# Routing the second expert layer tile by tile inside the attention, with rows scattered to fixed slots

## The diff under test

The second expert layer is routed as the first one is. Inside the attention each row tile is normalised one step earlier into `xio`, its second copy is made by ScalarE, its two experts are picked, ranked in PSUM and turned into slots, and GpSimd scatters both copies of the rows, with a code for the pair behind each row, to fixed regions of 2048 rows per expert in `x1_dram`. These regions are zeroed by 17 DMAs in the first graph layer. After the last tile, a count of tiles per expert gives two numbers for each of the 39 expert tiles, its expert and its place in `x1_dram`; TensorE spreads them into one row, and SyncE loads each tile contiguously at that place. GpSimd makes the pairs' indices from the codes and scatters results, three tiles behind. The store of the normalised rows, the choice for all tiles at once, the one-hot matrices, the table and the 39 gathers are gone. The diff, cut to its core:

```diff
# SyncE
+            def zero_piece(b):
+                sp.dma_start(x1_pieces[bass.ds(b, 1), :, :].rearrange("a p n -> (a p) n"), zeros[:, 0:8 * DX]).then_inc(s["x1_zeroed"], 16)
...
+            for b in range(NT // 2, NT):
+                zero_piece(b)
+            sp.dma_start(x1_tiled[L1 - 1], zeros[:, 0:DX]).then_inc(s["x1_zeroed"], 16)
...
-            def store_row(t, c):
-                half = c % 2
-                sp.wait_ge(s["ln_ready"], 2 * NT + t + 1)
-                sp.dma_start(xn1_tiled[bass.ds(t, 1), :, :].rearrange("a p n -> (a p) n"), xn_t[:, half, :]).then_inc(xn_out[half], 16)
...
+            def load_x1(t, v):
+                a = sp.value_load(et_row[0:1, bass.ds(t + P, 1)], min_val=0, max_val=L1 - 1)
+                sp.dma_start(xio[:, v, :], x1_tiled[bass.ds(a, 1), :, :].rearrange("a p d -> (a p) d")).then_inc(xg_in[v], 16)
...
+            def expert_loads1(t, c, i):
+                sp.wait_ge(m[1]["tr_done"], t + 1)
+                sp.wait_ge(m[1]["idx_ready"], t + 1)
+                load_x1(t + V, c % V)
...
# GpSimd
+            def pick(t, c, layer=0):
+                r, g, n = c % U, t + NT * layer, (E0, E1)[layer]
+                codes(t, c, layer)
+                pool.wait_ge(s["max_ready"], g + 1)
                 pool.sem_inc(s["pool_passed"], 1)
                 pool.tensor_copy(mx2[:, bass.ds(t, 1), :].rearrange("p a k -> p (a k)"), mxr[:, r, 0:TOPK])
                 own.link(pool.tensor_copy(ixe[:, r, :], ixr[:, r, 0:TOPK]))
                 pool.sem_inc(s["pool_passed"], 1)
...
+            def place_rows(t, c, layer=0):
+                r, g = c % U, t + NT * layer
                 if c == 0:
+                    pool.wait_ge(s["x1_zeroed" if layer else "x0_zeroed"], 16 * (NT + 1 if layer else E0 // 8))
+                pool.wait_ge(s["slot_ready"], g + 1)
+                pool.wait_ge(s["row1_ready"], g + 1)
                 pool.sem_inc(s["pool_passed"], 1)
                 for k in range(TOPK):
+                    pool.indirect_dma_start(out=(x0_dram, x1_dram)[layer], out_offset=bass.IndirectOffsetOnAxis(ap=slot4[:, r, k:k + 1], axis=0),
                                             in_=xio[:, 2 * r + k, :], in_offset=None).then_inc(rows_out[r], 16)
...
-            def gather(u, signals):
-                pool.indirect_dma_start(out=xg1[:, u, :], out_offset=None, in_=xn1_dram,
-                                        in_offset=bass.IndirectOffsetOnAxis(ap=idx_t[:, u, 0:1], axis=0)).then_inc(signals[u], 16)
...
+            def route_rows1(t, c, i):
+                if within(t, NT):
+                    pick(t, c, 1)
+                if within(t - 1, NT):
+                    place_rows(t - 1, c - 1, 1)
...
+            def pair_index1(t, c, turn):
+                pool.wait_ge(xg_in[c % V], 16 * turn + 16 + PAST)
+                wait(pool, y_out[c % V], 16 * turn + PAST)
+                pool.sem_inc(s["pool_passed"], 1)
+                pool.tensor_scalar(idx_t[:, c % V, :], xio[:, c % V, D:DX], -1.0, float(PAIRS), ALU.mult, ALU.add).then_inc(m[1]["idx_ready"], 1)
...
+            def scatter1(t, v):
                 pool.wait_ge(m[1]["y_ready"], t + 1)
+                pool.wait_ge(m[1]["idx_ready"], t + 1)
                 pool.sem_inc(s["pool_passed"], 1)
...
+            LAG = 3
...
             def expert_step1(t, c, i):
                 if within(t, T1):
-                    pool.wait_ge(s["idx1_ready"], t - V + 1)
-                    pool.sem_inc(s["pool_passed"], 1)
-                    gather(c % V, xg1_in)
+                    pair_index1(t, c, i + c // V)
                 if within(t - LAG, T1):
-                    scatter_results(t - LAG, (c - LAG) % V)
-            sweep(pool, expert_step1, V, V, T1 // V * V, T1 + LAG, V)
+                    scatter1(t - LAG, (c - LAG) % V)
...
# ScalarE
+            def second_row(t, c, layer=0):
                 r = c % U
+                act.wait_ge(s["ln_ready"], t + 1 + 2 * NT * layer)
                 act.activation(xio[:, 2 * r + 1, 0:D], xio[:, 2 * r, 0:D], ACT.Copy).then_inc(s["row1_ready"], 1)
...
+            act.wait_ge(s["x1_zeroed"], 16 * (NT + 1))
...
             def attention_step(t, c, i):
+                if within(t - 1, NT):
+                    sqrt_row(2 * NT + t - 1, c - 1)
+                if within(t + 1, NT):
+                    gates(t + 1, (c + 1) % 2)
                 if within(t + 2, NT):
                     exp_e(t + 2)
-                if within(t - 3, NT):
-                    copy_T(2 * NT + t - 3, t - 3, (c + 1) % 2, False)
-                if within(t + 1, NT):
-                    gates(t + 1, (c + 1) % 2)
+                if within(t - 1, NT):
+                    if c - 1 < NT - 1:
+                        second_row(t - 1, c - 1, 1)
+                    copy_T(2 * NT + t - 1, t - 1, (c - 1) % 2, False)
                 if within(t, NT):
                     tanh_o(t, c % 2)
-                if within(t - 1, NT):
-                    sqrt_row(2 * NT + t - 1, c - 1)
...
# VectorE
+            def choose(t, c, layer=0):
                 r = c % U
+                scores = bank[6][:, c % 2 * E0:c % 2 * E0 + (E0, E1)[layer]]
+                dve.wait_ge(s["proj_done"], t + 2 + 2 * NT * layer)
                 passed()
                 link(dve.max(mxr[:, r, :], scores))
                 passed()
                 dve.max_index(ixr[:, r, :], mxr[:, r, :], scores).then_inc(s["max_ready"], 1)
+            def slots(t, c, layer=0):
+                r, n = c % U, (E0, E1)[layer]
+                dve.wait_ge(s["rank_done"], t + 1 + NT * layer)
                 for k in range(TOPK):
+                    last = dve.scalar_tensor_tensor(out=junk[:, k, 0:n], in0=iota_e[:, 0:n], scalar=ixe[:, r, k:k + 1], in1=bank[7][:, 0:n],
                                                     op0=ALU.is_equal, op1=ALU.mult, accum_out=pos2[:, r, k:k + 1])
                 link(last)
+                dve.scalar_tensor_tensor(out=slot4[:, r, :], in0=ixe[:, r, :], scalar=float((S0, N)[layer]), in1=pos2[:, r, :],
                                          op0=ALU.mult, op1=ALU.add).then_inc(s["slot_ready"], 1)
...
-            def normalise_row(t, c):
...
+            def normalise_row1(t, c):
...
-                wait(dve, s["tr_done"], g)
-                wait(dve, xn_out[half], 8 * (t - half))
-                dve.tensor_scalar(xn_t[:, half, :], xs[:, bass.ds(t, 1), :].rearrange("p a d -> p (a d)"), mvl[:, half, 0:1], rsl[:, half:half + 1],
+                if c >= U:
+                    dve.wait_ge(rows_out[r], 8 * (t - r) + FULL)
+                dve.tensor_scalar(xio[:, 2 * r, 0:D], xs[:, bass.ds(t, 1), :].rearrange("p a d -> p (a d)"), mvl[:, half, 0:1], rsl[:, half:half + 1],
                                   ALU.subtract, ALU.mult).then_inc(s["ln_ready"], 1)
...
-            def choose1():
...
+            def count_tiles1():
+                dve.wait_ge(s["counts_done"], 2)
+                e = slice(0, E1)
+                flags, before = et_junk[:, e], tot[:, 3, e]
+                link(dve.tensor_scalar(toti[:, e], bank[7][:, e], float(P - 1), None, ALU.add))
+                link(dve.tensor_scalar(toti[:, e], toti[:, e], 7, None, ALU.arith_shift_right))
+                link(dve.tensor_copy(tot[:, 1, e], toti[:, e]))
+                link(dve.tensor_tensor_scan(tot[:, 2, e], ones_e[:, e], tot[:, 1, e], 0.0, ALU.mult, ALU.add))
+                link(dve.tensor_scalar(flags, tot[:, 2, e], tile_no[:, 0:1], None, ALU.is_le))
+                dve.reduce_sum(et_f[:, :], flags, X)
+                link(dve.scalar_tensor_tensor(out=before, in0=tot[:, 1, e], scalar=-1.0, in1=flags, op0=ALU.mult, op1=ALU.mult, accum_out=et_cols[:, 1:2]))
+                dve.tensor_scalar(et_cols[:, 0:1], et_f[:, :], float(E1 - 1), None, ALU.min)
+                link(dve.scalar_tensor_tensor(out=et_cols[:, 1:2], in0=et_f[:, :], scalar=float(NT), in1=et_cols[:, 1:2], op0=ALU.mult, op1=ALU.add))
+                dve.tensor_scalar(et_cols[:, 1:2], et_cols[:, 1:2], tile_no[:, 0:1], float(L1 - 1), ALU.add, ALU.min).then_inc(s["tiles_ready"], 1)
+                dve.wait_ge(s["tiles_spread"], 1)
+                dve.tensor_copy(et_row[0:1, :], bank[2][0:1, 0:2 * P]).then_inc(s["et_in"], 1)
...
-            def place1():
...
-            def onehots1():
...
-            def keep_table1():
...
             def attention_step(t, c, i):
                 if within(t + 1, NT):
-                    attention(t + 1, i + (c + 1) // 2, (c + 1) % 2, True)
+                    attention(t + 1, 2 * i + (c + 1) // 2, (c + 1) % 2, True)
+                if within(t - 1, NT):
+                    add_nodes(t - 1, (c - 1) % 2)
+                if within(t - 2, NT):
+                    choose(t - 2, c - 2, 1)
                 if within(t + 2, NT):
                     exponents(t + 2)
                 if within(t - 1, NT):
-                    add_nodes(t - 1, (c - 1) % 2)
-                if within(t - 2, NT):
```

(186 more changed lines are left out.)

178 lines of the change are left out of this document (30 added, 148 removed).

## The program it belongs to

```python
x = x + gnn0(layernorm(x), adj)            # first graph layer
x = x + ffn0(layernorm(x))                 # 64 experts, top 2, and a shared part
x = x + gnn1(layernorm(x), adj, adj)       # second graph layer, with attention
x = x + ffn1(layernorm(x))                 # the second expert layer:

def ffn1(xf):                              # xf is 2048 x 256
    logits = xf @ Wg                       # 8 experts
    topv, topi = top_k(logits, 2)
    gate_w = softmax(topv)
    h = relu(einsum('td,edh->teh', xf, W1) + b1)      # 256 -> 256
    y = einsum('teh,ehd->ted', h, W2) + b2            # 256 -> 256
    y = layernorm(y) * gamma + beta
    return sum(gate_w[:, :, None] * take_along_axis(y, topi[:, :, None], axis=1), axis=1)
```

## Where the time went without the edit

| | before |
|---|---|
| median of 3 runs | 752.21 us (751.77 to 752.83) |
| the profiled execution's own time | 750.54 us |
| its span in the profile | 748.7 us |
| TensorE (PE) busy | 650.5 us, 87% |
| VectorE (DVE) busy | 496.6 us, 66% |
| ScalarE (ACT) busy | 321.5 us, 43% |
| GpSimd (POOL) busy | 255.5 us, 34% |
| mean granted TensorE clock | 0.953 |
| DMA | 112.42 MB, mean 150 GB/s |
| chain that ended last | PE 66%, DVE 11%, issue 8%, POOL 6%, DMA 5% |

### Its profile

How to read it: one execution, slowest core, us unless ns; L and a number is a source line. 1 busy time by engine, 2 the same in 40 slices (tenths; PEclk the granted TensorE clock), 3 DMA queues, 4 the chain that set the end, 5 groups by cost and what they waited for, 6 DMA issues and landing times.

```text
span 748.7 us, 14519 instructions
## 1 busy us (share of the span) xinstructions
PE 650.5 (87%) x3939; PEld 566.6 (76%) x3940; DVE 496.6 (66%) x1341; ACT 321.5 (43%) x675; POOL 255.5 (34%) x349
## 2 busy tenths in 40 slices
PE   1899999999999999799999999999999209999830
PEld 0788888888999998688888888888888208677620
DVE  5788888866555555784897777677672664655547
ACT  5565556322333333386234434343342208666620
POOL 2006888853666567000000000000000016777740
PEclk9999999999999999899999999999999559999985
DMA  9997447013999995812612211311300302332328
GB/s 339 309 280 202 169 162 268 29 44 90 299 318 306 299 301 169 293 49 82 255 57 84 107 64 67 122 63 63 102 31 15 127 10 76 94 97 90 95 76 301
DMA packets 55638, 112.42 MB, mean 150 GB/s; under 512 B 8807, under 2 KB 35707, under 8 KB 51242
## 3 DMA queue, kind: packets, MB, share of 16 engines
q1 hardware_dynamic: 42986, 87.87, 35.9%
q0 software_dynamic: 8352, 17.73, 7.3%
q10 hardware_dynamic: 4256, 6.29, 2.4%
HBM read 88.74 MB, written 26.14 MB: 153 GB/s over the span
## 4 chain that ended last, share of the span: by engine, by line
PE 66%; DVE 11%; issue 8%; POOL 6%; DMA 5%; SPq 1%; ACT 1%; DVEq 0%; ACTq 0%; POOLq 0%
PE bank L1609 15%; PE bank L1366 15%; PE bank L1511 8%; PE bank L1380 8%; PE bank L1530 4%; DMA adj_buf<-xn_dram,idx_t 2%; PE bank L1580 2%; PE bank L1582 2%; PE banks L1445 2%; PE bank L1505 2%; POOL adj_buf L540 2%; DVE inc_buf L838 2%; PE bank L1445 1%; PE bank L1653 1%; POOL pick_k L463 1%
## 5 line engine op out<-in xcount | busy, mean ns | idle before, releaser
L1609 PE MATMUL bank<-rowsQ,adj_buf 128*128 128x258 f32 x512 | 114.8, 382 | 0.0
L1366 PE MATMUL bank<-rowsP,inc_buf 128*128 128x257 f32 x512 | 113.8, 380 | 0.0
L1380 PE MATMUL bank<-rowsP,inc_buf 128*128 128x257 f32 x480 | 110.6, 382 | 0.0
L556 POOL COPY idx_t<-tab 128x1 int32<-128x1 int32 x8 | 1.6, 194 | 314.9 <-DVEq L1227 314.8
L1366 PEld LDWEIGHTS bank<-rowsP,inc_buf 128*128 128x128 f32 x512 | 97.0, 190 | 14.1
L1609 PEld LDWEIGHTS bank<-rowsQ,adj_buf 128*128 128x128 f32 x512 | 95.9, 189 | 13.8
L1380 PEld LDWEIGHTS bank<-rowsP,inc_buf 128*128 128x128 f32 x480 | 88.8, 190 | 11.4
L505 POOL DMA_INDIRECT pairs_dram<-slbc,idx_t x64 | 60.5, 945 | 43.5 <-DVE slbc L1015 29.6
L730 ACT ACTIVATE negs<-negs 128x2048 f32<-128x2048 f32 x16 | 30.6, 1911 | 66.1 <-DVE negs L1233 66.1
L661 ACT ACTIVATE xT_t<-bank 128x192 f32<-128x192 f32 (+1 forms) x103 | 35.6, 347 | 48.6 <-PE bank L1505 39.6
L548 POOL DMA_INDIRECT pairs_dram<-adj_buf,pair_t x39 | 40.6, 1041 | 19.8 <-issue 9.2
(11 more groups left out here) (252 smaller groups left out, 1337.9 us busy)
## 6 DMA issues: line engine op xcount, KB each, us to landing
adj_buf<-in_adjb SPq DMA_DIRECT2D x24, 1024.0 KB, 5.2
wm<-in_moe SPq DMA_DIRECT2D x32, 384.0 KB, 3.9
w_sb<-in_moe SPq DMA_DIRECT2D x32, 384.0 KB, 5.1
w_sb<-in_adjb SPq DMA_DIRECT2D x8, 1024.0 KB, 6.8
x_dram<-rowsQ SPq DMA_DIRECT2D x8, 771.0 KB, 12.7
xio<-x_dram SPq DMA_DIRECT2D x64, 96.4 KB, 4.0
inc_buf<-pairs_dram SPq DMA_DIRECT2D x16, 256.0 KB, 5.0
w_sb<-in_w ACTq DMA_DIRECT2D x2, 2048.0 KB, 13.4
```

The source lines that it names most:

```text
L1366: last = pe.matmul(dst[:, 0:cols], lhs[:, half, j * P:(j + 1) * P], rhs[:, j, 0:cols], start=(j == 0), stop=(j == NT - 1))
L1380: last = pe.matmul(bank[2 + half][:, 0:D + 1], inc_buf[:, half, j * P:(j + 1) * P], rowsP[:, j, 0:D + 1], start=(j == 0), stop=(j == NT - 1))
L1609: last = pe.matmul(bank[2 + half][:, 0:DA], adj_buf[:, half, j * P:(j + 1) * P], rowsQ[:, j, 0:DA], start=(j == 0), stop=(j == NT - 1))
```

## A guess before measuring

The prediction took TensorE to bound the attention and GpSimd the experts, with TensorE taking over there without gathers. It summed 752.2 + 3 (attention) - 18 (gap) - 15 (experts) = 722 us, range 712 to 734.

## Timing with the edit

Change in run time: -4.0%.

The changed kernel takes 721.99 us (median of 4 runs, 721.11 to 722.34), against 752.23 us for the kernel before in the same comparison. The ratio is 0.9596, 95% interval 0.9579 to 0.9612: 30 us faster.

What follows compares the result with a forecast made beforehand.

Steps and rivals of the forecast that it cites:

- The experts: First transposes to last scatter's start: 106 us become 86 at 2.2 a tile, plus 5 for the last layernorm; 15 us less.
- The price of 2.03 us: Experts, per tile: with TensorE fed, 37 matmuls take 5 us and a tile is 15, so 2.03 us.
- The allowance up to 2.2: Experts, per tile: 2.2 us taken instead of 2.03, as ScalarE is nearly as full there; 86 us in all.
- The gap ahead of the experts: Attention's last product to experts' first transposes, 38.4 us: only the last tile's routing, scatter and load remain; 18 us less.
- the mis-sized term: Attention: routing per tile, mostly on VectorE and GpSimd, two small rank matmuls a tile on TensorE; 3 us more for 16 tiles.
- the way to a slower kernel that the prediction named: Attention: rank, transposes and logits wait in TensorE's order, 2.3 us in each of 16 steps; 756 us, chance of slower 0.04.
- GpSimd's load: Experts: without gathers GpSimd has about 1.3 us of work a tile, and TensorE takes over.

## Afterwards

### Why the prediction was right, and what it mis-sized

The forecast was 722 us and the measured time is 721.99 us. The mechanism was right, but that the two agree this closely is luck. In the two traces the experts gained 1.5 us more than forecast, the stretch ahead of them 0.6 us less, and the change cost 2.5 us more, so the spans differ by 28.4 us and not by 30. The medians differ by 30.2, as the profiled execution of the kernel before lay 1.7 us under its median.

- **The main cause is two stretches in which something other than the products set the pace, and they are independent.** One is the experts themselves: GpSimd issued a gather (0.97 us) and a scatter (1.04 us) for each of 39 tiles, and with its gaps a tile took 2.60 us in the middle, while TensorE can do one in 2.08. The other is the routing of all tiles at once between the attention and the experts, 37.2 us without useful products. With the gathers alone replaced by contiguous loads the kernel before took 733.9 us (18.1 less), with the one-hots and the table alone left out 742.9 us (9.1 less), and with both 724.6 us (27.4 of the 30.2 us). Those kernels leave out work that the result needs and only price the parts. That it is the gathers' time on GpSimd and not their landing follows from the changed kernel with a gather per tile added whose data nobody reads: 34 us more. Moving the choice, the counts and the slots into the attention was not tried alone; against the kernel with both edits it shortened the gap by 6.4 us and lengthened the attention by 3.6, and the time went from 724.6 to 722.0.
- **The experts.** The prediction said that without gathers TensorE takes over at 2.2 us a tile plus 5 us for the last layernorm, 15 us less. The experts went from 107.1 to 90.6 us, 16.5 less. The price of 2.03 us from a window in which TensorE was fed was good (2.08 measured). The allowance up to 2.2 was made because ScalarE was taken for nearly full; it is busy for 32.6 of 40 us and holds nothing up. Yet 86 us was close, as the first and the last tile run less densely: from the first transposes (605.4) to the end of the last tile's products (690.0) it takes 84.6 us, and 6.0 more to the last scatter. The Trainium skill, page "DMA: Bandwidth & Descriptors", section "SWDGE vs HWDGE vs iDMA", says that DMAs issued from GpSimd have their descriptors computed by software on its own cores, while those of the SyncE queue are made by hardware. The traces agree: each gather held GpSimd for 0.97 us, and the contiguous loads hold no compute engine.
- **The gap ahead of the experts.** The prediction said that the last tile still needs its pick and slots, a scatter and a load, 18 us less. The gap fell from 37.2 to 19.8 us, 17.4 less. Of the old gap 10 us were the one-hots and the table (with only them left out it was 27.3 us). Both halves of the new gap are near the forecast of 10 us each: 8.9 from the last product to the last slot, 11.0 from there to the transposes. The prediction took 618.5 us for the first transposes, which are those of the second tile; the first tile's are at 617.25. As the same pair of instants was compared on both sides, nothing hung on it. The second half is no longer VectorE's: the last scatters of rows go out one by one (two of them 1.26 us apart, the last 1.75 us behind), the last lands 2.7 us after its issue, at 602.2 us, SyncE issues the first contiguous load from 603.25 us on, and the transposes start at 605.42.
- **The attention: the mis-sized term.** The prediction said 3 us more for the routing and put the zeroing of 17 MB into the first graph layer at no price. The traces show 5.5 us: 3.5 in the attention and 2.0 ahead of it. From the attention's first use of its second product to the last, the traces of the four kernels with the old attention (the kernel before and the three made from it) have 216.6 or 216.7 us, and both traces of the new one 220.1. A step of TensorE was 14.57 us and is 14.71 in the middle of the attention, with two rank matmuls more and the second product cut once for the transposes; over the eleven steps that are alike in each kernel that is 1.5 us. Another 1.6 lie in two early steps (28.0 us before, 29.6 after). There the old kernel had few transposes and logits or none yet, since they ran two and three tiles behind the product; now they run one behind. Part of this is only moved: the last of them stood behind the last product before. TensorE does not wait for VectorE or GpSimd in the attention: it is busy for 198.9 of 199 us. So the way to a slower kernel that the prediction named, a stall of 2.3 us a step, did not come; the ranks wait for work of three tiles back.
- **The part ahead of the attention.** The zeroing costs TensorE nothing there. Its DMAs are issued from 57.2 to 132.0 us, and from the second row tile's product in the first graph layer to the first expert's transposes TensorE takes 150.8 us both with them (33.6 to 184.4) and without (32.3 to 183.1). Of the 2.0 us, 1.3 are there before the first zeroing DMA, and 0.7 come after 314 us, where the granted clock is 0.94 (0.96 in the trace before). Why is open; the same instants vary between traces of the same code, by up to 1.1 us at the second product's first matmul (363.0 to 364.1 us in four traces of the old attention, 365.1 and 364.7 with the change).
- **GpSimd's load.** The prediction gave it 1.3 us of work a tile. With a gather per tile added back to the changed kernel it took 756.4 us (one run), 34 more, and tiles 2.92 us apart, from which its own share is 1.58 us. It has 0.50 us to spare per tile; a gather with its gap takes 1.34 us (1.07 + 0.27), so less than half of one fits.

### What to carry to other kernels

Price a stage by the engine that sets its pace and by a window in which the next one was fed: GpSimd at 2.7 us a tile over the whole stretch, against TensorE's 2.03 in such a window, gave the gain of the experts to 1.5 us. Where a stage between two products works on all tiles at once, ask which part of it needs the last tile; only that part, and the DMAs behind it, has to stand there. An idle time in front of an instruction of an engine that is not the limit may be waiting and not issue, so it shows how much room is left only when that engine is loaded until it is the limit.

### What the runs showed of the hardware that was not expected

GpSimd's smallest operations took six to eleven times as long beside large VectorE operations. Here is the timeline of both engines in one step of the changed attention:

```profile
480.50 2.29 DVE L1155 TENSOR_TENSOR negs<-slbc,rowsQ 128x2048 f32<-128x2048 f32 x1
480.83 2.00 POOL L443 COPY mx<-mxr 128x2 f32 x1 [5.97 <-DVE ixr L873]
482.77 0.18 POOL L444 CAST ixe<-ixr 128x2 f32<-128x2 uint32 x1
482.82 2.29 DVE L1157 SCALAR_TENSOR_TENSOR negs<-negs 128x2048 f32<-128x2048 f32 x1
483.16 2.14 POOL L446 TENSOR_SCALAR pick_k<-iota_e,ixe 128x8 f32<-128x8 f32 x1 [0.21 <-POOL ixe L444]
...
485.27 0.45 POOL L447 TENSOR_SCALAR pick_k<-iota_e,ixe 128x8 f32<-128x8 f32 x1
```

The same two operations for the last tile but one, where VectorE's large operations are over:

```profile
568.91 0.18 POOL L443 COPY mx<-mxr 128x2 f32<-128x2 f32 x1 [5.67 <-DVE ixr L873]
...
569.50 0.32 POOL L446 TENSOR_SCALAR pick_k<-iota_e,ixe 128x8 f32<-128x8 f32 x1 [0.21 <-POOL ixe L444]
```

The copy of two numbers per partition took 2.00 us and ended at 482.83 us, 0.04 after VectorE's operation. In the twelve tiles with these VectorE operations beside it the copy took 2.00 to 2.07 us, in the last two tiles 0.18; in the first graph layer it took 0.185 us (median of 13). VectorE paid nothing: its three large operations took 2.28 to 2.29 us in both kernels. The Trainium skill, page "SBUF — State Buffer", section "SBUF: two separate sides", says that the two engines share a pair of ports under an exclusive lock, which a VectorE operation with two inputs in SBUF can hold for its whole length against a GpSimd operation that reads SBUF. The trace agrees, with GpSimd as the one that waits. It holds nothing up in these steps, as TensorE is busy for 198.9 of 199 us; a pick on the path could lose about 3.6 us a tile, an estimate from the two operations above ((2.00 - 0.18) + (2.14 - 0.32)).
